# Expert tiles sorted into four sets instead of three, with the borders at 28, 37 and 41 of 43 token groups

**Profiler page.** One profiled execution on the slowest core, in us unless ns is written; L12 is line 12 of the kernel. 1 busy time (PEld: TensorE's weight loads), 2 busy tenths in 40 slices (PEclk: granted clock), 3 DMA queues, 4 the chain that ended last, 5 costly groups with the idle time before them and its releaser, 6 DMA issues. The chain is left out here.

```text
span 3407.7 us, 63255 instructions
## 1 busy us (share of the span) xinstructions
PE 2485.6 (73%) x14076; PEld 1881.6 (55%) x14077; DVE 2189.8 (64%) x7761; ACT 1659.2 (49%) x4362; POOL 2430.8 (71%) x2518
## 2 busy tenths in 40 slices
PE   5999995788777767667675377777777787777772
PEld 4877774454444434334443166666666676666761
DVE  6899997688876767767665344444444444677773
ACT  5988886556554545545553033333333333333331
POOL 4777772077777777777777777777777777777774
PEclk7999998566665667766666578888889878778785
DMA  7878773133332333323323254444444444799994
GB/s 293 274 267 271 261 265 107 35 98 104 104 105 92 102 96 101 101 91 101 98 93 95 74 132 127 127 126 113 111 112 112 113 112 113 240 305 304 306 285 166
DMA packets 401886, 522.41 MB, mean 153 GB/s; under 512 B 65596, under 2 KB 329490, under 8 KB 390514
## 3 DMA queue, kind: packets, MB, share of 16 engines
q1 hardware_dynamic: 318546, 373.60, 36.6%
q0 software_dynamic: 83232, 147.75, 12.5%
HBM read 257.02 MB, written 264.08 MB: 153 GB/s over the span
## 5 line engine op out<-in xcount | busy, mean ns | idle before, releaser
L1107 POOL DMA_INDIRECT ytk<-yo,idxy x1080 | 1051.9, 974 | 329.3 <-issue 326.3
L1098 POOL DMA_INDIRECT xed<-xr,idxs x1014 | 998.9, 985 | 392.0 <-issue 307.2
L1514 ACT ACTIVATE yo<-wide,gi 128x128 f32<-128x128 f32 x1080 | 307.8, 368 | 861.3 <-DMA ytk<-yo,idxy 827.8
L1863 DVE SCALAR_TENSOR_TENSOR ae<-the,bank 128x256 f32<-128x256 f32 x270 | 113.3, 420 | 606.2 <-ACT the L1505 605.5
L1367 PE MATMUL wide<-wdt,hT 64*128 x2160 | 373.6, 323 | 171.6 <-DVE hT L1872 168.7
L1349 PE MATMUL bank<-wgu,xeT 128*128 x2160 | 371.9, 326 | 155.3 <-ACT xeT L1499 152.9
L1349 PEld LDWEIGHTS bank<-wgu,xeT 128*128 128x128 f32 x2160 | 331.8, 234 | 197.7 <-issue 196.6
L1367 PEld LDWEIGHTS wide<-wdt,hT 64*128 64x128 f32 x2160 | 314.6, 221 | 222.8 <-issue 219.8
L1277 PE MATMUL wide<-xn,e 128*128 128x128 f32 (+3 forms) x1024 | 278.7, 396 | 1.6 <-ACT e L1436 1.6
L594 POOL TENSOR_TENSOR weff<-w,gam 128x384 f32<-128x384 f32 x338 | 268.6, 828 | 8.8 <-DMA tokb<-in_tokb 8.8
L1285 PE MATMUL wide<-ident,xr 128*128 128x128 f32 x169 | 44.6, 413 | 256.0 <-DVE xr L1607 256.0
(11 more groups left out here) (334 smaller groups left out, 5064.5 us busy)
## 6 DMA issues: line engine op xcount, KB each, us to landing
xin<-xed SPq DMA_DIRECT2D x1080, 74.0 KB
ytk<-zeros SPq DMA_DIRECT2D x42, 1536.0 KB, 9.7
yg<-ytk SPq DMA_DIRECT2D x42, 1536.0 KB
xs<-in_xcol SPq DMA_DIRECT2D x42, 1280.0 KB, 6.7
ytk<-yo,idxy POOLq DMA_INDIRECT x1080
xed<-xr,idxs POOLq DMA_INDIRECT x1014
H<-in_ximg SPq DMA_DIRECT2D x4, 2704.0 KB, 21.9
h1d<-H SPq DMA_DIRECT2D x42, 256.0 KB, 9.5
```

Source lines behind the costliest of these rows:

```text
L1098: p.indirect_dma_start(xed[:, :], bass.IndirectOffsetOnAxis(ap=idxs[:, slot, j, k:k + 1], axis=0), xr[:, slot, j, :], None).then_inc(scat[ ...
L1107: p.indirect_dma_start(ytk[:, :], bass.IndirectOffsetOnAxis(ap=idxy[:, slot, j:j + 1], axis=0), yo[:, slot % ES, j, :], None)\
L1514: last = a.activation(yo[:, slot % ES, j, :], eO[slot % 2][:, j * D:(j + 1) * D], ACT.Copy, scale=gi[:, slot, j, 0:1])
```

**Old kernel.**

- median of 3 runs: 3404.18 us (3403.26 to 3407.26)
- profiled execution: time, span: 3409.52 us, 3407.7 us
- TensorE, VectorE, ScalarE, GpSimd busy: 73%, 64%, 49%, 71% of the span
- granted TensorE clock, mean: 0.766
- DMA: 522.41 MB, 153 GB/s over the span

**Computes.**

```python
topk_p, topk_i = jax.lax.top_k(router_probs, K)          # K = 6 experts per token
...
hg = jnp.einsum('ecd,efd->ecf', expert_in, w_gate)       # rows sorted by expert
hu = jnp.einsum('ecd,efd->ecf', expert_in, w_up)
expert_out = jnp.einsum('ecf,edf->ecd', jax.nn.silu(hg) * hu, w_down)
...
sparse = jax.ops.segment_sum(fg[:, None] * expert_out.reshape(-1, D), dst, num_segments=N + 1)[:N]
return shared_out + sparse.reshape(B, S, D)
```

**Patch.** A third border stands at 41 groups, so the tiles come in four sets. Groups 37 to 40 are loaded and summed once the first 262 quads are scattered (QS3; the first two borders stand at 184 and 238), and groups 41 and 42 after all 270. The rows of `h4` that are loaded ahead into `h4k` are now those of groups 41 and 42 instead of 37 to 41. VectorE keeps one more copy of the counts (`taken3`), and the late tables take a further transposition and five rounds instead of four. The columns of the small table `col` are renumbered; that part is cut here.

```diff
-GSTEPS = ((0, 28), (28, 37), (37, GA))
+GSTEPS = ((0, 28), (28, 37), (37, 41), (41, GA))
...
-QS, QS2 = (-(-(TOPK * TG * stop + NE) // TG) for _, stop in GSTEPS[:2])
+QS, QS2, QS3 = (-(-(TOPK * TG * stop + NE) // TG) for _, stop in GSTEPS[:3])
 SUMS = QS + 10
-KEPT = 5
-PARTS = 4
+KEPT = GA - GSTEPS[2][1]
+PARTS = 5
...
             weave(sp, border, NQ, NQ, rows, ES, SUMS, move_sums, NS)
-            sp.dma_start(h4k[:, :, :, :].rearrange("p g j d -> p g (j d)"),
-                         h4d[TG * 128 * C2:TG * 128 * (C2 + KEPT), :].rearrange("(g p j) d -> p g (j d)", p=128, j=TG))\
-                .then_inc(n["h4k_in"], 16)
+            for g in range(C3, GR):
+                nj = tiles_of(g)
+                sp.dma_start(h4k[:, g - C3, 0:nj, :], h4d[TG * 128 * g:TG * 128 * g + nj * 128, :]
+                             .rearrange("(p j) d -> p j d", p=128)).then_inc(n["h4k_in"], 16)
             pipeline(sp, 0, GR, move_sums, begin=NS, end=C2)
+            spread_up_to(QS3)
+            pipeline(sp, 0, GR, move_sums, begin=C2, end=C3)
             spread_up_to(NQ)
-            for s in range(C2, GR + 2):
+            for s in range(C3, GR + 2):
                 if s < GR:
-                    load_y(s, s % 2, s // 2, s < C2 + KEPT)
+                    load_y(s, s % 2, s // 2, True)
                 store_out(s - 2, s % 2, (s - 2) // 2)
...
                 pe.transpose(rB[0:NE, 0:128], taken[:, :], ident[:, :])
-                pe.transpose(rB[0:NE, 256:384], taken2[:, :], ident[:, :]).then_inc(n["late_p"], 1)
+                pe.transpose(rB[0:NE, 256:384], taken2[:, :], ident[:, :])
+                pe.transpose(rB[0:NE, 384:512], taken3[:, :], ident[:, :]).then_inc(n["late_p"], 1)
...
-            braid(v, CUT2, WHOLE[1], LATE, order, 0, GR)
+            braid(v, CUT2, CUT3, LATE, order, 0, GR)
+            v.wait_ge(n["taken_r"], C3)
+            link(v.tensor_copy(taken3[:, :], taken[:, :]))
+            braid(v, CUT3, WHOLE[1], LATE, order, 0, GR)
...
-                kept = isinstance(g, int) and C2 <= g < C2 + KEPT
-                own = h4k[:, g - C2, 0:nj, :] if kept else h4s[:, slot, 0:nj, :]
+                kept = isinstance(g, int) and g >= C3
+                own = h4k[:, g - C3, 0:nj, :] if kept else h4s[:, slot, 0:nj, :]
```

More of the change, by code:

```diff
@@ L911, in back @@
     EI = 8
-    C1, C2 = GSTEPS[0][1], GSTEPS[1][1]
+    C1, C2, C3 = GSTEPS[0][1], GSTEPS[1][1], GSTEPS[2][1]
     early = ExitStack()
@@ L943, in back @@
     taken2 = sb("taken2", [128, NE])
+    taken3 = sb("taken3", [128, NE])
     first1 = sb("first1", [128, NE])
@@ L950, in back @@
     oh = sb("oh", [NE + 1, M0])
-    col = sb("col", [NE + 1, 48])
+    col = sb("col", [NE + 1, 80])
     coli = sb("coli", [NE, 2], I32)
@@ L1064, in back @@
     CUT2 = place_of(C2, LATE) + 1
+    CUT3 = place_of(C3, LATE) + 1
     eT_ = (bank[0], bank[2])
@@ L1389, in lists_late @@
                 pe.transpose(rB[0:NE, 0:128], taken[:, :], ident[:, :])
-                pe.transpose(rB[0:NE, 256:384], taken2[:, :], ident[:, :]).then_inc(n["late_p"], 1)
+                pe.transpose(rB[0:NE, 256:384], taken2[:, :], ident[:, :])
+                pe.transpose(rB[0:NE, 384:512], taken3[:, :], ident[:, :]).then_inc(n["late_p"], 1)
                 pe.wait_ge(n["late_v"], 2)
-                pe.matmul(rB[0:NE + 1, 128:132], before[0:NE, 0:NE + 1], col[0:NE, 16:20], start=True, stop=True)
-                pe.matmul(rB[0:NE + 1, 132:136], ones[0:NE, 0:NE + 1], col[0:NE, 16:20], start=True, stop=True)
+                pe.matmul(rB[0:NE + 1, 128:133], before[0:NE, 0:NE + 1], col[0:NE, 16:21], start=True, stop=True)
+                pe.matmul(rB[0:NE + 1, 133:138], ones[0:NE, 0:NE + 1], col[0:NE, 16:21], start=True, stop=True)
                 pe.matmul(rB[0:1, 192:192 + NE], col[0:NE, 13:14], ident[0:NE, 0:NE], start=True, stop=True)\
@@ L1737, in constants @@
                 link(v.memset(col[C:C + 1, 2:3], 128.0 * 16384))
-                link(v.memset(col[C:C + 1, 19:20], 128.0 * 16384))
+                link(v.memset(col[C:C + 1, 20:21], 128.0 * 16384))
                 link(v.memset(col[C:C + 1, 8:9], float(ZR)))
-                link(v.memset(col[C:C + 1, 35:36], float(ZR)))
+                link(v.memset(col[C:C + 1, 68:69], float(ZR)))
                 link(v.tensor_copy(token[:, :], tokeni[:, :]))
@@ L1800, in tables_late @@
                 link(v.tensor_scalar(coli[:, 1:2], coli[:, 0:1], 7, None, ALU.logical_shift_right))
[L1801 to L1805, removed]
@@ L1806, in tables_late @@
-                link(v.tensor_tensor(col[0:C, 10:11], col[0:C, 36:37], col[0:C, 1:2], ALU.subtract))
-                link(v.tensor_tensor(col[0:C, 11:12], col[0:C, 37:38], col[0:C, 36:37], ALU.subtract))
+                link(v.tensor_copy(col[0:C, 39:40], coli[:, 1:2]))
+                for k, at in ((37, 256), (38, 384)):
+                    link(v.tensor_scalar(col[0:C, 7:8], rB[0:C, at:at + 1], float(CAP), None, ALU.min))
+                    link(v.tensor_scalar(coli[:, 0:1], col[0:C, 7:8], 127.0, None, ALU.add))
+                    link(v.tensor_scalar(coli[:, 1:2], coli[:, 0:1], 7, None, ALU.logical_shift_right))
+                    link(v.tensor_copy(col[0:C, k:k + 1], coli[:, 1:2]))
@@ L1808, in tables_late @@
+                link(v.tensor_tensor(col[0:C, 45:46], col[0:C, 36:37], col[0:C, 1:2], ALU.subtract))
+                link(v.tensor_tensor(col[0:C, 46:49], col[0:C, 37:40], col[0:C, 36:39], ALU.subtract))
                 link(v.tensor_scalar(col[0:C, 16:17], col[0:C, 1:2], 128.0, None, ALU.mult))
-                link(v.tensor_scalar(col[0:C, 17:19], col[0:C, 10:12], 128.0, None, ALU.mult))
-                link(v.tensor_tensor(col[0:C, 10:11], col[0:C, 38:39], col[0:C, 37:38], ALU.subtract))
@@ L1811, in tables_late @@
-                link(v.tensor_scalar(col[0:C, 19:20], col[0:C, 10:11], 128.0, None, ALU.mult))
-                v.nop(nofuse=True).then_inc(n["late_v"], 1)
+                v.tensor_scalar(col[0:C, 17:21], col[0:C, 45:49], 128.0, None, ALU.mult).then_inc(n["late_v"], 1)
+                v.wait_ge(n["late_v"], 2)
                 v.wait_ge(n["late_p"], 2)
-                link(v.tensor_copy(col[:, 20:24], rB[0:C + 1, 128:132]))
-                link(v.tensor_copy(col[:, 24:28], rB[0:C + 1, 132:136]))
@@ L1816, in tables_late @@
[L1816 to L1821, removed]
+                link(v.tensor_copy(col[:, 49:54], rB[0:C + 1, 128:133]))
@@ new lines, in tables_late @@
+                link(v.tensor_copy(col[:, 54:59], rB[0:C + 1, 133:138]))
+                link(v.tensor_scalar(col[:, 54:55], col[:, 54:55], 128.0 * M0, None, ALU.max))
+                for part in range(1, PARTS - 1):
+                    link(v.tensor_tensor(col[:, 54 + part:55 + part], col[:, 53 + part:54 + part], col[:, 54 + part:55 + part], ALU.add))
+                link(v.tensor_tensor(col[:, 50:54], col[:, 50:54], col[:, 54:58], ALU.add))
+                link(v.tensor_tensor(col[:, 59:64], col[:, 49:54], col[:, 16:21], ALU.add))
@@ L1822, in tables_late @@
+                link(v.tensor_copy(col[0:C, 72:73], col[0:C, 5:6]))
                 for part in range(1, PARTS):
-                    link(v.tensor_tensor(col[0:C, 40 + part:41 + part], col[0:C, 39 + part:40 + part],
+                    link(v.tensor_tensor(col[0:C, 72 + part:73 + part], col[0:C, 71 + part:72 + part],
                                          col[0:C, 15 + part:16 + part], ALU.add))
-                link(v.tensor_tensor(col[0:C, 32:36], col[0:C, 40:44], col[0:C, 20:24], ALU.subtract))
+                link(v.tensor_tensor(col[0:C, 64:69], col[0:C, 72:77], col[0:C, 49:54], ALU.subtract))
@@ L1828, in tables_late @@
                         v.wait_ge(n["late_p"], 2 + part)
-                    rows_of(m, col[:, 20 + part:21 + part], col[:, 28 + part:29 + part], col[:, 32 + part:33 + part],
+                    rows_of(m, col[:, 49 + part:50 + part], col[:, 59 + part:60 + part], col[:, 64 + part:65 + part],
                             part == PARTS - 1).then_inc(n["late_v"], 1)
@@ L1904, in add_up @@
                 if kept:
-                    v.wait_ge(n["h4k_in"], 16)
+                    v.wait_ge(n["h4k_in"], 16 * KEPT)
                 else:
[L1907 to L1910, removed]
+                    v.wait_ge(h4_in[slot], 16 * (rnd + 1))
                 v.tensor_tensor(y[:, :, 2, :], y[:, :, 2, :], own, ALU.add).then_inc(n["add3_r"], 1)
```

**After the run.** Change in run time: -0.58%.

The changed kernel takes 3385.96 us (median of 6 runs, 3381.63 to 3388.22) against 3403.72 us before (6 runs, 3399.91 to 3411.4). The ratio is 0.9942 with a 95% interval of 0.9931 to 0.9953: faster by 0.58%, which is 19.7 us of 3403.72 (16.0 to 23.5); the two medians themselves lie 17.8 us apart.

A forecast was written before the change was run, and what follows sets the result against it. The end was taken to be bound by what follows the last scatter of expert results, with GpSimd pacing the expert part. 3404.18 less 22 for four groups summed earlier, nothing counted for the table round, gave 3382 us, within 3377 to 3390.

The forecast's parts named there:

- the end is a chain of loads and sums: Behind the last scatter: groups summed one after another, paced by loads, 5.5 us each; moving four out takes 22.0 us off.
- The tenths more that a smaller load was to give: Behind the last scatter: loading one and a quarter groups in place of two may give some tenths of a us more.
- four groups fit into the time of the last 32 scatters: Beside the last scatters, 41 us: 22 us of sums fit into VectorE's 34.76 us of idle time.
- some 10 us had been forecast as spare: VectorE's idle time before the end: some 10 us to spare after summing the four early groups.
- the fifth table round of about 7 us is hidden: Late tables, ahead of the expert part: 6.9 us, 8 with small column operations, hidden while results wait for GpSimd; counted as nothing.
- the 14.65 us that the forecast read off: Before the first scatter of results: room from the `yo` write at 1974.80 to that scatter at 1989.45, for the extra round.
- a scatter costs 1.28 us "whatever the others do": Expert part: GpSimd's own issue sets the pace, (1051.9 + 329.3) / 1080 = 1.28 us per scatter, so 32 take 41 us.

**Why the prediction was right, and which term it missed.**

The main cause of the measured gain: the sums of groups 37 to 40 moved from behind the last scatter of results to beside the last scatters. The end behind the last scatter's start fell from 38.33 to 16.35 us, by 21.98 us. Put back into the end, with the four sets and their tables kept, the four groups took the gain with them (3405.09 us against 3407.88 us of the kernel before, ratio 0.9994, 0.9983 to 1.0006). With only two of the four moved, by a border at 39, the end was 26.90 us and the kernel took 3394.38 us, in between. The forecast was 22 us off, 3382 us in place of 3404.18; measured were 3385.96 us.

Point by point:

- That the end is a chain of loads and sums, group after group at 5.5 us, and that the change takes four of them out, 22.0 us: right, 21.98 us measured. The tenths more that a smaller load was to give did not come: from the start of the last scatter to the first sum it was 8.92 us before and 8.96 us after.
- That four groups fit into the time of the last 32 scatters: right. They were summed in 21.3 us (3342.59 to 3363.89), and VectorE then idled 12.62 us until group 41 was loaded; some 10 us had been forecast as spare.
- That the fifth table round of about 7 us is hidden, because results wait for GpSimd there: right. It took 6.96 us, the first scatter of results followed the last scatter of tokens after 0.30 us, and the kernel with the extra round and the old end was not slower (ratio 0.9994). There was more room than the 14.65 us that the forecast read off: in the kernel before the first results were written from 1965.61 us on, and the write at 1974.80 from which it counted was a later one. What showed of the tables is some tenths: in each of the five profiled kernels with a fifth round two scatters of tokens beside the late tables took 1.09 to 1.19 us in place of 0.96, about 0.4 us more in all.
- That a scatter costs 1.28 us "whatever the others do": this is the step that was wrong, and with it the sum lacked a term. An undisturbed scatter follows the last after 1.262 us (40.38 / 32); the mean of 1.28 us already held what VectorE's sums add. Summing four groups beside the last scatters lengthened those 32 steps by 2.35 us, 1.43 us of it on a single scatter of 2.39 us. Leaving out these sums, with all loads and stores kept, brought the steps back to 40.40 us. As the scatters set the pace, that came straight off the gain: 21.98 - 2.35 = 19.6 us. The measured gain agrees (19.7 us by the ratio, 17.8 us between the medians), but its interval of 16.0 to 23.5 us holds 22 us as well: the total alone could not show the missing term, the stretches of the traces do.

The two profiled executions differ by 23.8 us of span, which must not be read as the gain. 5.82 us of that lie before the first scatter of results, whose start varies between 1981.7 and 1989.5 us among the six profiled executions of kernels that share nearly all the work up to there; the changed kernel has one table round more in it, not less. The first scatter of tokens, long before the tables, shows where they come from:

```profile
681.55 1.31 POOL L1098 DMA_INDIRECT xed<-xr,idxs  x1 [83.34 <-DVE xr L1704]
676.27 1.31 POOL L1100 DMA_INDIRECT xed<-xr,idxs  x1 [83.29 <-DVE xr L1710]
```

The first row is of the kernel before, the second of the changed kernel: 5.28 of the 5.82 us stand here already. The 1.65 us that the earlier scatters took longer lie within the same sort of spread: 1339.5 to 1341.9 us for this stretch among the five kernels that sum the woven groups in full. The kernel before stands at the low end of it, one execution each, so a part owed to the new order of the tiles is not ruled out. The rest is 21.98 - 2.35.

One thing stays open: through what VectorE's sums hold up a scatter, and why one scatter takes 2.39 us and another beside the same additions is not held at all. Moving the sums to another engine was not tried.

**What to carry to other kernels.**

Work that waits for the last member of a sorted list can start earlier if one more border is put into the list, provided that what decides the border (here a table round) is hidden and that the pacing engine has enough left to do (here 40 us) to cover it. Price the moved work twice: what it leaves behind in the end, and what it does to the pacing engine that it now runs beside. The mean interval of a pacemaker is no constant: compare it with the interval in a stretch where the other engine rests.

**What the runs showed of the hardware.**

With the sums of groups 0 to 40 left out, GpSimd's scatters of results, indirect transfers of 128 rows, took 0.954 to 0.977 us each and followed each other after 1.262 us. Beside VectorE's additions of two SBUF operands they can take longer. In the changed kernel 929 of the 1080 scatters of results had no sum of a group beside them, and the longest of these took 0.97 us. Of the 151 that had, 99 took 0.99 to 1.49 us, one took 2.39 us, and 51 took 0.98 us or less. When a scatter starts doesn't decide it by itself: the one of 2.39 us began 0.09 us before a run of four additions of 128x384, another that began 0.10 us before such a run took 0.96 us. Beside VectorE's operations that read one operand from PSUM, a copy of 64x512 and products of 128x256, none of 490 scatters that had no sum beside them took more than 0.97 us. Over the kernel the sums of groups 0 to 40 cost the scatters 1383.92 - 1362.43 = 21.5 us, and the time about as much: with them left out the kernel took 3363.49 us, 0.9871 of the kernel before where the changed kernel takes 0.9942. The part of it in which groups 0 to 36 are summed took 1341.19 us with the sums and 1322.03 us without, 0.5 us for a group; the four groups that the change moved cost 2.35 us, 0.6 us each.

The Trainium skill, page "SBUF — State Buffer", section "Who interferes with whom", says that a VectorE instruction with two SBUF inputs contends with a GpSimd instruction that reads SBUF, and that one with at most one SBUF input does not, outside VectorE's 2-port modes. The trace agrees with the second half (at most 0.97 us beside the copies and products) and with the first in part: 100 of 151 scatters beside the sums were longer, 51 were not, and beside small operations of 128x24 and 128x48, whose inputs also lie in SBUF, none of 262 scatters without a sum beside them took more than 0.97 us. The same section reports a probe in which `tensor_tensor` did not stall a transfer issued by GpSimd; here it did, and the measurement decides.
